# The fourth unit's first values and a quarter of the queries' products change places in TensorE's list

## The edit

In TensorE's list of each step, `values(p, 3, 0)` goes behind `tile_T(p - 1, 5)` and `q_product(p + 2, 3)`. `tile_T(p - 1, 5)` does something only in step p = 8, in which neither of the other two has a batch. Both of them have one in the steps p = 0 to 5. The jobs' order on the three banks and the lists of the other engines stay as they were.

```diff
             for p in range(-4, B + 35):
                 attn_maxima(p + 4, 2)
                 tile_down(p - 1, 1)
-                values(p, 3, 0)
                 tile_T(p - 1, 5)
                 q_product(p + 2, 3)
+                values(p, 3, 0)
                 norm2_T(p - 1)
                 q_product(p + 2, 1)
                 tile_up(p - 1, 2, 1)
```

## The computation

```python
x = x + tanh(g_xattn[0]) * xattn(layernorm(x), ctx, w_q, w_kv, w_out, b_out)   # 16 heads of 64, 120 context rows
x = x + tanh(g_ffn[0]) * ffn(layernorm(x), W1, W2, Wr)                         # 8 experts, 2 per token, DFF 1024

q = x @ w_q                                  # xattn
k, v = split(context @ w_kv)
attn = softmax(q @ k.T * scale)
out = (attn @ v) @ w_out + b_out
```

## Where the time went without the edit

| what | before |
|---|---|
| time, median of 3 | 528.88 us |
| the profiled execution: time / span | 530.4 / 528.7 us |
| TensorE matmuls busy | 486.9 us (92%) |
| VectorE busy | 363.8 us (69%) |
| ScalarE busy | 371.2 us (70%) |
| GpSimd busy | 369.9 us (70%) |
| chain that ended last, TensorE's share | 66% |
| mean granted TensorE clock | 0.983 |

### Its profile

One profiled execution on the slowest core, in us unless ns is written; L12 is line 12 of the kernel. 1 busy time (PEld: TensorE's weight loads), 2 busy tenths in 40 slices (PEclk: granted clock), 3 DMA queues, 4 the chain that ended last, 5 costly groups with the idle time before them and its releaser, 6 DMA issues.

```text
span 528.7 us, 17694 instructions
## 1 busy us (share of the span) xinstructions
PE 486.9 (92%) x6692; PEld 436.4 (83%) x6692; DVE 363.8 (69%) x866; ACT 371.2 (70%) x577; POOL 369.9 (70%) x414
## 2 busy tenths in 40 slices
PE   2889689999999999999688999989999999999993
PEld 2877568888888878888468899979999999999993
DVE  5799899898988989998887757553344443444431
ACT  1788989999899989988764577544555655556551
POOL 5369779798999999899968766564554645455432
PEclk9999989999999999999989999998999999999998
DMA  7953416154360725325073638886888888788712
GB/s 289 398 195 95 167 38 204 51 185 140 99 208 34 243 67 182 124 95 195 24 268 110 255 118 303 251 254 150 260 226 245 241 226 265 212 256 239 211 22 31
DMA packets 35061, 94.87 MB, mean 179 GB/s; under 512 B 4507, under 2 KB 24475, under 8 KB 27645
## 3 DMA queue, kind: packets, MB, share of 16 engines
q1 hardware_dynamic: 25812, 82.79, 45.2%
q0 software_dynamic: 8592, 10.81, 11.9%
q10 hardware_dynamic: 576, 0.14, 0.1%
HBM read 74.45 MB, written 19.28 MB: 177 GB/s over the span
## 4 chain that ended last, share of the span: by engine, by line
PE 66%; POOL 12%; DVE 9%; ACT 5%; issue 5%; DMA 3%; POOLq 0%; SPq 0%; ACTq 0%; DVEq 0%
PE st_bank L1707 20%; PE j_bank L1707 15%; PE o_bank L1707 14%; PE j_bank L1852 4%; POOL pT L618 3%; POOL stage L663 3%; PE max_pair L1908 2%; PE j_bank L1713 2%; PE st_bank L1929 2%; POOL table L637 2%; PE j_bank L1811 2%; DMA stage<-in_w 2%; PE max_pair L1970 1%; DMA w2s<-in_wq 1%; PE j_bank L1876 1%
## 5 line engine op out<-in xcount | busy, mean ns | idle before, releaser
L1541 DVE SCALAR_TENSOR_TENSOR hT<-hf,h_scale,hT 128x512 f16<-128x512 f32 x78 | 58.9, 758 | 87.2 <-ACT hT L1016 87.1
L1707 PE MATMUL st_bank<-xsT,w_tile 128*128 128x128 f16 x1872 | 113.3, 221 | 2.1 <-DVE xsT L1535 1.4
L1707 PEld LDWEIGHTS st_bank<-xsT,w_tile 128*128 128x128 f16 x1872 | 109.6, 99 | 3.0 <-DVE xsT L1535 1.6
L730 POOL DMA_INDIRECT out<-yt,row_of x39 | 62.7, 1607 | 57.0 <-DVE yt L1550 42.3
L1010 ACT ACTIVATE hf<-st_bank,z_scale 128x512 f32<-128x512 f32 x78 | 52.9, 678 | 45.2 <-PE st_bank L1707 39.2
L618 POOL TENSOR_TENSOR pT<-pT 120x512 f16<-120x512 f32 x64 | 77.3, 1223 | 7.3 <-ACT pT L884 7.1
L1707 PE MATMUL o_bank<-w2s,hT 128*128 x600 | 69.7, 273 | 0.3 <-DVE yt L1550 0.3
L1016 ACT ACTIVATE hT<-hf,h_scale 128x512 f16<-128x512 f32 x78 | 56.3, 722 | 10.5 <-PE o_bank L1707 4.2
L1707 PEld LDWEIGHTS o_bank<-w2s,hT 128*128 128x128 f16 x600 | 57.6, 98 | 7.1 <-issue 0.8
L883 ACT ACTIVATE pT<-st_bank,exp_bias,logit_scale 120x512 f32<-120x512 f32 x64 | 50.0, 781 | 14.0 <-PE st_bank L1932 12.7
L663 POOL TENSOR_SCALAR stage<-stage,upw 128x512 f32<-128x512 f32 x32 | 56.5, 1766 | 4.1 <-ACT w_hi L983 4.1
(11 more groups left out here) (226 smaller groups left out, 1022.7 us busy)
## 6 DMA issues: line engine op xcount, KB each, us to landing
w_tile<-w_split SPq DMA_DIRECT2D x39, 1024.0 KB, 6.3
stage<-in_w SPq DMA_DIRECT2D x16, 1024.0 KB, 5.1
w_split<-w_hi SPq DMA_DIRECT2D x8, 512.0 KB, 2.8
w_split<-stage SPq DMA_DIRECT2D x8, 512.0 KB, 3.8
out<-x SPq DMA_DIRECT2D x17, 128.0 KB, 3.2
xin<-in_x SPq DMA_DIRECT2D x8, 256.0 KB
w2s<-in_wkv SPq DMA_DIRECT2D x2, 1024.0 KB, 11.9
xres<-in_x SPq DMA_DIRECT2D x16, 128.0 KB, 2.1
```

Source lines behind the costliest of these rows:

```text
L730: pool.indirect_dma_start(out=out[0:rows], out_offset=bass.IndirectOffsetOnAxis(row_of[:, t:t + 1], 0), in_=yt[t % XG][:], in_offset=None, ...
L1541: nc.vector.scalar_tensor_tensor(out=hT[par][:, 1, 4 * a:4 * a + 4, :], in0=hf[par][:, 512 * a:512 * a + 512].rearrange("p (c n) -> p c n" ...
L1707: ins = pe.matmul(out, lhs[i](a), rhs[i](c), start=(i == 0 and a + c == 0), stop=(i == n - 1 and a == 1))
```

## Measured

The edit cost 1.1% of the run time.

The changed kernel takes 533.88 us, the median of 5 runs (533.17 to 537.76), against 528.88 us before (526.72 to 530.07 in five). The ratio is 1.0111, with a 95% interval of 1.0066 to 1.0155: slower by about 5 us. The profiled execution has a span of 532.1 us; TensorE's matmuls are busy 485.1 us of it (486.9 before).

A forecast was written before the change was run, and what follows sets the result against it. TensorE, 92% busy, was taken to set the pace in batches 0 to 7. Losses in six batches summed to 4.4 us, counted as 3.7 after slack, giving 532.6 us, range 529.5 to 536.0.

The forecast's parts named there:

- The gain, the wait before the values filled: Before the fourth unit's values, TensorE idle 0.67 us: the quarter starts 0.84 us earlier, the pair ends near 165.7, not 166.15.
- The loss one item on: At the queries' second quarter: later values delay VectorE's split that frees its bank, so it starts 0.55 us later.
- The other way that was named: VectorE's waits fall where TensorE has other work: three batches gain 0.46 us each, near 527.5 us; faster by over 0.3%: 0.10.
- The step where the third quarter already waited: Next batch: the quarter still waits for the split of oT until 195.87, so nothing is gained and 1.2 us lost.
- The first step: The first batch, whose banks rotate otherwise: a loss near 0.4 us.
- The other steps: Batches after the first: three put near 0.55 us of loss each, two near 1.0 to 1.2.
- The slack that was to take up part: Other slack was to absorb part of the 4.4 us loss, so 3.7 us was counted.

## Review

### Why the prediction was right, and where it was wrong

**The main cause.** VectorE takes its work in order. In its list the normalisation of the fourth unit's first values stands ahead of the split of the queries' first quarter, and that split frees the bank of the second quarter. The change made those values 1.3 us later relative to the work around them, VectorE stood idle up to 1.35 us for them, and TensorE then waited 0.78 to 0.86 us for the bank in five steps, 4.2 us in all; before, it never waited there. These five waits, less the 1.9 us of idle time that the change filled, are 2.3 us of the 4.75 us by which the six steps grew. All waits of TensorE listed in them grew by 3.2 us (9.8 against 6.6); the rest was not traced one by one. With that split ahead of the normalisation the changed kernel took 529.1 us instead of 533.9, and the kernel before 526.3 instead of 528.1. By the ratios to the kernel before on the same chip that is 0.95% against 0.3%, so about two thirds of what the move takes off is a cost of the change. The other part goes by the split of another operand, oT, which stands behind a split of weights in VectorE's list. Moved ahead alone, it took the changed kernel to 530.1 us; with both moves it took 527.2 us, and neither wait was left. How much the kernel before would gain from that second move was not measured, and the two moves do not add up, so their shares are not fixed.

**The direction and the total: right.** 532.6 us was forecast, 533.88 measured, in the range of 529.5 to 536.0. The terms as forecast (three steps of 0.55 us, two of 1.0 to 1.2, one of 0.4) add up to 4.05 to 4.45 us, and the sum of 4.4 is their upper end.

**The gain, the wait before the values filled: right.** It said that the third quarter of the queries' products would start at once and the pair, quarter and values, end 0.45 us sooner. In step 3 the changed kernel was 3.00 us behind at the start of the step (161.62 against 158.62), 3.13 us just ahead of the pair (166.67 against 163.54), and 2.55 us after it (168.70 against 166.15): 0.45 us gained since the step's start, 0.58 on the pair itself. The 0.13 us above the forecast are the split of oT, which ended that much sooner, because the weights' split ahead of it took 0.88 us and not 1.02.

**The loss one item on: right where it was worked out.** It forecast the second quarter of the queries 0.55 us later in step 3. It was 3.60 us behind there (170.19 against 166.59): 0.60 us more than at the step's start, 0.47 us more than just ahead of the pair. The other way that was named, in which VectorE's waits fall where TensorE has other work and the kernel gets faster, to 527.5 us, did not come: TensorE waited 0.78 to 0.86 us in each of the five steps.

**The step where the third quarter already waited: wrong.** The prediction kept that wait for the split of oT (until 195.87 us in step 4) and put 1.2 us on the step. It cost 0.15 us (31.34 against 31.19). In the kernel before the wait came from VectorE's weights' split L1378 ahead of it, which had waited 0.29 us for ScalarE and then taken 1.48 us. In the changed kernel L1378 started about 0.3 us ahead of the end of the first of GpSimd's two subtractions (the low parts of the probabilities, L618), took 0.88 us, and no wait for the split of oT was left; the 0.86 us for the first quarter's split came in its place. The rows, before and then changed:

```profile
193.73 1.48 DVE L1378 SCALAR_TENSOR_TENSOR stage<-stage,upw,w_hi 128x512 f16<-128x512 f32 x1 [0.29 <-ACT w_hi L983]
```

```profile
196.82 0.88 DVE L1378 SCALAR_TENSOR_TENSOR stage<-stage,upw,w_hi 128x512 f16<-128x512 f32 x1
```

A wait whose own cause is a close race is not a fixed floor for the next kernel.

**The first step: wrong.** It was put near 0.4 us and grew by 1.48 us (36.23 against 34.75). The bank order there spares the second quarter the wait, but VectorE's idle time of 1.35 us moved its list: another weights' split, L1212, started later, and a product of v waited 0.40 us for it. The values, which had run inside the wait for the split of oT, now came behind it; with that split moved ahead on VectorE, step 0 took 34.95 us, although the product of v then waited 0.74 us. So it is the wait for the split of oT that counts here; the rest of this account is read from one trace, and no run isolates it. The step's length is not the clock's doing: in a second execution of the changed kernel, with the full clock from 66 to 70 us where the first had 0.54 to 0.60, it took 36.17 us.

**The other steps.** Step 1 grew by 1.67 us (put at 1.0), steps 2, 3 and 5 by 0.19, 0.61 and 0.65 us (put near 0.55 each). The errors nearly cancel: 4.4 us forecast, 4.75 us measured.

**The slack that was to take up part: not found.** 0.7 us had been taken off for it. The six steps grew by 4.75 us and the medians by 5.0, so nothing was taken up behind them. That the profiled executions end only 3.4 us apart goes with the 6 us that the one of before ran at a granted clock of 0.50; on a second chip the changed kernel again took 192.70 us for the six steps (192.72 in the first), at a ratio of 1.0095.

**What stays open.** With only the first quarter's split ahead of the normalisation, the one profiled execution (531.25 us) takes as long for the six steps as the changed kernel (192.52 against 192.72 us), through a spell at the lower clock in step 0 and another wait from step 3 on, while the median of ten is 2 us lower. Which of the two the others lacked has not been traced, so the 4.8 us that this move gives stand on the medians and not on the trace. Why moving the values back by one item more cost 11 us is told only in part: 6.9 us of it stand in steps 1 to 5.

### What to carry to other kernels

To fill an idle slot by pulling one item ahead pushes another back. Before doing so, look up in the list of the engine that reads the item pushed back what stands right behind that read, and whose buffer it frees; here that was worth more than the slot. When an engine in order waits for an item, move the independent work behind that wait ahead of it along with the change: both moves together were faster than the change alone by 6 us. Even so the exchange on TensorE won nothing that was shown: with both moves its ratio to the kernel before is 0.9997, and the kernel before with one of them has 0.9970. To compare two profiles, take a stretch between two rows that both have, at one granted clock, rather than the spans.

### What the runs showed of the hardware

VectorE's weights' split and GpSimd's subtraction delay one another, and little time decides which of them pays. In the changed kernel GpSimd's L618 (a subtraction for the probabilities; two stand in a row) took 1.16 us in the median and up to 1.63. VectorE's L1378 (a low part of weights) took 0.74 us at least, and up to 1.73 in the kernel that also has VectorE's split of the queries' first quarter moved ahead of the normalisation. In the changed kernel (step 3) L1378 began at 165.47, inside the first of the two subtractions (164.65 + 1.16 = 165.81), took 0.88 us, and the pair took 2.73 us. In step 4 with that split ahead it began at 197.00, where the second subtraction had just begun (195.84 + 1.13 = 196.97): now the pair took 2.27 us and L1378 1.67. It ended 0.56 us after the pair's end (198.67 against 198.11). The traces of all eight runs agree, wherever the pair has no gap (62 to 262 us): where L1378 began 0.05 to 0.96 us after the pair, it ended 1.70 or 1.71 us after the pair's start, and the pair took 2.7 us; where it began 1.08 to 1.80 us after, it ended 2.8 us after the start, and the pair took 2.3 us. So from 0.96 to 1.08 us, 0.12 us later, L1378 went from 0.74 to 1.73 us. The one that comes second seems to wait for the whole instruction of the other.

The Trainium skill, page "SBUF — State Buffer", section "Who interferes with whom", has this rule: the port pair that the two engines share is an exclusive lock, a VectorE instruction with two SBUF inputs contends with a GpSimd instruction that reads SBUF, and "Issue order, not op shape, decides who blocks." The trace agrees: L1378 reads the staged weights and their high part, both in SBUF, and of the same pair it was once VectorE (0.88 against 1.67 us) and once GpSimd (2.27 against 2.73 us) that was held up.

The race goes with the wait of 0.5 us that vanished from one step under the change, and with the wait of about 0.85 us for the split of oT that came in two other kernels (the first quarter's split moved ahead; the values one item later still). It was read from durations; no run took GpSimd's work away to isolate it.

TensorE's clock was the other surprise. Nearly the same gaps, of 1 to 2 us, were followed by the lower level or not, from one execution to the next: from 76 to 78 us the granted clock was 0.50 with the first quarter's split moved ahead and 1.00 in the other execution of the changed kernel, after a gap of 2.03 us in both.
